# A graph network on one core: early relation edges from 16 source tiles in place of 15

**Profile.** How to read it: one execution, slowest core, us unless ns; L and a number is a source line. 1 busy time by engine, 2 the same in 40 slices (tenths; PEclk the granted TensorE clock), 3 DMA queues, 4 the chain that set the end, 5 groups by cost and what they waited for, 6 DMA issues and landing times.

```text
span 2688.3 us, 41486 instructions
## 1 busy us (share of the span) xinstructions
PE 2385.6 (89%) x11183; PEld 1794.5 (67%) x11184; DVE 1338.4 (50%) x2819; ACT 572.5 (21%) x1718; POOL 1619.8 (60%) x1701
## 2 busy tenths in 40 slices
PE   7799999999699999999999799997799798756666
PEld 4589999999456588888777576775455555544444
DVE  6788888888676721112473334333344334322232
ACT  1366666666000000000111101111122122000000
POOL 5777777720057777777000477664675767777776
PEclk9899999999899999999999999998899899887887
DMA  3033333322476698563543456543465455333443
GB/s 111 22 117 113 115 115 115 115 114 115 123 191 188 185 321 275 151 188 99 178 134 131 148 169 188 180 152 97 149 188 164 129 165 178 107 102 104 121 120 102
DMA packets 203202, 388.39 MB, mean 144 GB/s; under 512 B 52864, under 2 KB 136942, under 8 KB 202890
## 3 DMA queue, kind: packets, MB, share of 16 engines
q1 hardware_dynamic: 52356, 180.31, 20.0%
q0 software_dynamic: 66944, 111.48, 15.5%
q10 hardware_dynamic: 83718, 94.32, 10.3%
HBM read 244.89 MB, written 141.08 MB: 144 GB/s over the span
## 4 chain that ended last, share of the span: by engine, by line
PE 69%; DVE 12%; issue 7%; POOL 5%; DVEq 3%; ACT 2%; DMA 1%; PEldq 0%; PEld 0%; SPq 0%; POOLq 0%; ACTq 0%
PE agg L1043 16%; PE agg L1164 14%; PE y L920 13%; PE agg L984 9%; POOL gathered L817 5%; PE y L961 5%; PE agg L1039 4%; PE prod L905 2%; PE y L1043 1%; DVE onehot L1981 1%; PE y L964 1%; ACT gathered L1293 1%; PE y L863 1%; DMA gathered<-table_rel,idx_rel 1%; DVEq L453 1%
## 5 line engine op out<-in xcount | busy, mean ns | idle before, releaser
L817 POOL DMA_INDIRECT gathered<-table_rel,idx_rel x840 | 809.8, 964 | 583.2 <-ACTq L1409 259.0
L1164 PE MATMUL agg<-gathered,onehot 128*128 x2072 | 578.7, 435 | 198.7 <-DVE onehot L1981 124.5
L1164 PEld LDWEIGHTS agg<-gathered,onehot 128*128 128x128 f32 x2072 | 433.3, 217 | 338.7 <-issue 272.6
L1981 DVE SCALAR_TENSOR_TENSOR onehot<-iota,keybase,edges 128x256 f32<-128x256 f32 x518 | 241.2, 484 | 622.7 <-PE agg L1164 508.7
L801 POOL DMA_INDIRECT edges_parted<-stream x416 | 401.9, 966 | 177.6 <-issue 126.5
L762 POOL DMA_INDIRECT edges_bucketed<-edges,stream x416 | 401.1, 964 | 148.7 <-issue 123.8
L984 PE MATMUL agg<-h_sb,stream 128*128 128x257 f32 x1250 | 334.9, 392 | 0.0
L1043 PE MATMUL agg<-gathered,stream 128*128 128x256 f32 x1250 | 271.4, 380 | 0.0
L1043 PEld LDWEIGHTS agg<-gathered,stream 128*128 128x128 f32 x1250 | 238.7, 191 | 32.9
L961 PE MATMUL y<-gathered,rel_sb 128*128 128x128 f32 x1300 | 235.0, 290 | 12.4 <-ACT gathered L1293 11.0
L961 PEld LDWEIGHTS y<-gathered,rel_sb 128*128 128x128 f32 x1300 | 218.2, 192 | 36.1 <-ACT gathered L1293 14.1
(11 more groups left out here) (209 smaller groups left out, 2401.8 us busy)
## 6 DMA issues: line engine op xcount, KB each, us to landing
table_rel<-rel_sb ACTq DMA_DIRECT2D x200, 256.0 KB, 3.1
stream<-weights_dense SPq DMA_DIRECT2D x41, 832.0 KB
stream<-weights_dense SPq DMA_DIRECT2D x41, 768.0 KB
weights_dense<-stream SPq DMA_DIRECT2D x25, 832.0 KB, 3.4
stream<-counts_dense SPq DMA_DIRECT2D x50, 416.0 KB
table_rel<-zeros ACTq DMA_DIRECT2D x16, 1280.0 KB, 19.8
weights_dense<-stream SPq DMA_DIRECT2D x25, 768.0 KB, 3.2
stream<-counts_dense SPq DMA_DIRECT2D x50, 384.0 KB
```

Source lines behind the costliest of these rows:

```text
L817: pool.indirect_dma_start(gathered[:, slot * D:(slot + 1) * D], None, tables[n], bass.IndirectOffsetOnAxis(ap=idx_rel[:, c:c + 1], axis=0) ...
L1164: mm = pe.matmul(agg[b][:, 0:D], onehot[:, place * 2 + k, :], gathered[:, bass.ds(((p + pairs0) & (GP - 1)) * (2 * D) + k * D, D)], start= ...
L1981: nc.vector.scalar_tensor_tensor(onehot[:, place * 2:place * 2 + 2, :], iota[:].unsqueeze(1).broadcast_to([P, 2, P]), keybase[:, bass.ds(t ...
```

**Old kernel.**

| what | before |
| --- | --- |
| device time, median of 3 | 2696.95 us |
| the profiled execution's own time | 2690.09 us |
| its span | 2688.3 us |
| PE busy | 2385.6 us, 89% |
| DVE busy | 1338.4 us, 50% |
| POOL busy | 1619.8 us, 60% |
| ACT busy | 572.5 us, 21% |
| gathers of relation rows (L817) | 840, first start 1508.6 us, last start 2675.4 us |
| POOL idle before a gather, until the table was allowed (L1409) | 259.0 us in 2 waits, the longest 225.2 us |
| POOL idle before a gather, until PE had used a place of the ring | 89.5 us in 73 waits |

**Task.**

```python
# third layer, K_HOPS = 2, ALPHA = 0.5
for _ in range(K_HOPS):
    msg = jax.ops.segment_sum(norm[:, None] * h[src], dst, num_segments=N)
    h = (1.0 - ALPHA) * msg + ALPHA * x
h = jax.nn.relu(h)
return h @ W.T + b

# fourth layer, 8 relations, applied twice (W0, b0 then W1, b1)
xt = jnp.einsum('ni,rio->rno', x, W)
msg = jax.nn.relu(xt[edge_type, src] + b)
return jax.ops.segment_sum(msg, dst, num_segments=num_nodes)
```

**Modification.**

`EARLY` goes from 15 to 16. With it the edges of one more source tile are in the first part, the second hop runs alone for 16 tiles, and nine tiles of it, not ten, are placed between the visits of the first relation pass. The same constant divides the second relation layer's rows: 16 tiles beside `rel1b` and 9 beside `rel2a`. There are now 24 half steps for 25 turns, so `step_at` computes the step in place of looking it up; it has the same values as before where there is work.

```diff
-    EARLY = 15
+    EARLY = 16
     KEYS = 2 * TILES
     STEPS = range(EARLY, TILES + 3)
...
         def step_at(i):
 
-            return STEPS[(i + 1) // 2], (i + 1) % 2
+            return EARLY + (i + 1) // 2, (i + 1) % 2
```

**Estimate beforehand.** PE alone bounds until the first gather, then PE and POOL's gather queue relay and the last gather sets the end. About 6 us plus 4 to 8 us, summed as 10 to 12 off 2697, gave 2686 us, range 2671 to 2700.

**Effect.** The edit hardly moved the run time (+0.3%).

The changed kernel takes 2705.72 us (median, 2699.0 to 2710.7), the kernel before 2697.2 us beside it. The ratio is 1.003, 95% interval 1.0023 to 1.0038: slower by about 8.5 us. The forecast was 2686 us with a range of 2671 to 2700. The profiled execution has a span of 2699.4 us, against 2688.3 us before.

A forecast was written before the change was run, and what follows sets the result against it.

The forecast's parts named there:

- The first gather 19 us later: Before the gathers: one more second-hop tile, 18.96 us of PE, moves the first gather from 1508.6 to about 1527.5 us.
- The late rows and the lead of POOL: First layer: late rows complete at about 1890 us, 17 to 20 gathers fewer left, POOL about 26 us ahead.
- waiting for the ring: After the late rows: little of POOL's lead reaches the end, because POOL waits for PE to free the ring.
- PE's idle time between the layers, 6 us to come back: Last second-hop product to next layer's first: some 22 us of sums in 35 us; about 6 of 13 us come back.
- The 4 to 8 us to come back at the end of the first layer's late pass: End of the second pass, where POOL leads again: 4 to 8 us gained from one product more and fewer gathers.
- The gain of 10 to 12 us: Whole kernel: PE's idle time coming back in two places, summed to 10 to 12 us of gain in 2697.
- The rival of the prediction: Second layer's gathers wait for the sixteenth tile's rows; only half of 19 us comes back, about 2707 us; slower 0.15.

**Why the prediction was wrong.**

**The main cause.** The second layer's last pass lost its pacing by the gathers, and PE's own work per tile then kept the end back by 9 us. Parting the edges at 16 source tiles moves 16 of a layer's 420 gathers from its late pass to its early pass, in both relation layers. In the first layer they fill a wait. In the second there is no such wait: its early pass is paced by the gather queue, so 16 gathers of 1.25 us more there (20 us) and a queue 2 us later put its end 22 us later (2476.3 to 2498.4 us). The last pass got 16 gathers fewer, which is 20 us of queue time, but became only 11 us shorter (206.9 to 196.0 us), because with 148 gathers it is no longer paced by them. PE's own program took 7.84 us per destination tile there, against 7.4 us of gathers (148 x 1.25 / 25). PE waited for landed gathers only 0.5 us in that pass and finished 16.8 us after the start of the last one, where it was 7.8 us before. Of the forms whose last pass keeps its loop, the four with edges parted at 15 have 7.6 to 7.9 us there, and the two with edges parted at 16 have 16.8 and 19.9 us. In the changed kernel those 9 us, with 2.1 us of a later last gather, are the 11 us between the two profiled executions; the medians are 8.5 us apart. The balance had been close before: PE waited 6.2 us for gathers in the 206.9 us of that pass.

Three runs bear this out. With everything of the change but the parting, which stays at 15, the kernel took 2694.91 us against 2694.67 us before, and the last sum came 7.9 us after the last gather. With the change and no one-hots made in the last pass, the pass took 195.9 us, as long as with them, and DVE (VectorE) waited 181.8 us of it for PE, so DVE does not pace it. With the change and the last pass written out with constant limits, so that PE and DVE have no loop, register loads or branches there, PE waited 54.1 us for gathers, and the pass took 187.9 us and ended 6.5 us after the last gather. That kernel took 2701.47 us, 6.7 us more than the kernel before beside it, and the kernel before in the same form 2698.0 us, so 3.5 us of the 8.5 us remain between them, and their cause is not shown.

**The first gather 19 us later: right, and harmless.** The prediction put one more tile of the second hop, 18.96 us of PE, ahead of the first gather. It moved from 1508.6 to 1528.3 us, for 1527.5 forecast. Alone (second hop's schedule at 16 and 9, edges and second layer as before) it changed nothing: ratio 0.9994, interval 0.9985 to 1.0004. The last gather in the changed kernel started only 2.1 us later than before.

**The late rows and the lead of POOL: nearly right in size.** The prediction had the gather queue (POOL) about 26 us ahead when the late source tiles' rows are complete. Late gathers restarted at 1892.9 us with 16 more done (forecast 1890 and 17 to 20), a lead of 22.7 us, and the wait for the late rows fell from 33.8 to 5.5 us. That the lead would then be spent waiting for the ring was right too: those waits rose from 89.5 to 110.5 us.

**PE's idle time between the layers, 6 us to come back: wrong in sign.** The prediction counted 22 us of sums in a stretch of 35 us, took the other 13 us for waiting, and gave destination tiles no cost of their own. From the last product of the second hop to the first product of the next layer, the kernel before ran 64 matmul records of sums (16 visits, each summing a pair of gathers into a tile) in 35.5 us, the changed one 108 (27 visits) in 48.1 us, at a granted clock of 0.76 and 0.86. That is 1.8 to 2.2 us of time for a visit. In the changed kernel 12.9 us of it are the gaps of 1.4 to 2.9 us ahead of six tiles' first sums. The stretch got 12.5 us longer, since two more destination tiles of the first pass are left for it and have no second-hop work beside them. It moved the first product of the next layer from 1926.6 to 1936.1 us. It does not show in the end: with the parting put back to 15 this product started at 1928.8 us, 7 us earlier than in the changed kernel, and the last gather started no earlier (2677.8 against 2677.6 us).

**The 4 to 8 us to come back at the end of the first layer's late pass: not seen.** Its last sum came at 2159.7 us instead of 2154.9 us. Profiled executions whose edit lies only in the kernel's last pass differ by more at that point (2163.4 us without the last pass's one-hots, against 2154.9 us before), so the 5 us are no finding either. The two gains, 6 and 4 to 8 us, add up to 10 to 14 us, where the prediction wrote 10 to 12.

**The step that failed** is the sum's treatment of the second layer. The prediction followed the 16 gathers through the first layer, where they pass a wait, and let the second run with the queue as if the end of the kernel were the last gather plus a constant. It named the last gather as what sets the end, and so priced the second layer's last pass at nothing. The last gather did come only 2.1 us later; the distance from it to the end went from 7.8 to 16.8 us. The gain of 10 to 12 us that the sum took from the first layer did not appear either. The rival of the prediction (slower because the second layer's gathers wait for the sixteenth tile's rows, 2707 us) had the time, by luck, and not the reason: the changed kernel has only two waits of POOL for a table, 244.0 us ahead of the first gather and 5.5 us at the first layer's late rows, and none in the second layer.

**What stays open.** The 7.84 us per tile were not split further between drain, register loads, branches and loop. The written-out form took away the control code of both PE and DVE; that PE's is the one that counted rests on DVE's 181.8 us of waiting for PE in the last pass without one-hots. The 3.5 us between the two written-out forms, and why the written-out changed kernel showed no clear gain over the plain one, have no cause shown.

**What to carry to other kernels.**

When two engines pace a stage within a few per cent of each other, work taken from the slower one shortens it only until the other takes over, while the stage that receives the work can pay in full. Before balancing two passes through one constant, work out both rates per loop turn in each pass, the fixed cost of a turn included, and check every place where the constant is used: here it did the first layer no harm and cost 8.5 us in the second. Look at the distance from the last transfer to the last result as well as at the last transfer.

**What the runs showed of the hardware.**

- A loop turn on PE with a drain, register limits and branches left a gap of 2.3 to 2.7 us ahead of its first matmul, with and without one-hots to wait for. Where a tile's relation products, 7.13 us of matmuls, lie between the turns, no such gap is seen: PE's timeline of the changed kernel shows no idle stretch over 0.8 us from 1936 to 2110 us.

```profile
2002.27 7.13 PE L920 MATMUL y<-rel_sb,turned 128*128 128x512 f32 x16 [0.75 <-issue]
2009.24 0.38 PE L890 MATMUL turn_ps<-ident,post 128*128 128x128 f32 x2
2009.46 3.62 PE L1164 MATMUL agg<-gathered,onehot 128*128 x16
2013.33 7.13 PE L920 MATMUL y<-rel_sb,turned 128*128 128x512 f32 x16 [0.25 <-issue]
```

- The profile put 38.6 us of PE's idle time in the changed kernel's last pass down to "DVE onehot". With the one-hots left out the pass was as long (195.9 and 196.0 us), and 38.2 us were put down to a register load of DVE. A releaser in the waits is the last event seen, not proof that the engine waited for it.
- The same sums ran slower where PE was less busy. Sixteen records took 3.46 us on the chain at a granted clock of 1.00 (1996 to 2022 us; the level of 2.4 GHz), and twelve took 4.54 us in the last pass, at a clock of 0.66 there (2603 to 2608 us), which mixes that level and the one of 1.2 GHz. The Trainium skill, "TensorE: Matmul & The Clock Gate", section "Wait — 56ns, not 53.3ns?", gives a start-to-start time of N / 2.4 GHz plus about 2.5 ns at the upper level and N / 1.2 GHz at the lower one. For 256 columns that is an estimate of 109 and 213 ns by that page, and 216 ns per record here (3.46 / 16) agrees with two such steps at the upper level, 378 ns (4.54 / 12) with a mixture of both.
